# The first FFN product moved from a block of its own into the next group's attention, and the second product's parts into the routing

## The diff under test

- `att`, the attention's output, is written into `x1` itself, four tiles instead of two, and the input of the first FFN product (`n2T`) is laid into the memory of `n2`, tile by tile, in place of the memory of `q`.
- `head` has no FFN blocks any more. The 12 blocks run in seven places of the attention (FILL1), and the 24 parts of the second product after it, from `turn_nh` through the routing to the next group's values (FILL).
- ScalarE's GELU blocks and GpSimd's subtractions go between the steps of the attention accordingly; the order of VectorE's steps is changed, and its four sums of FFN and residual come later.
- The output is sent by tile, each with a semaphore of its own, and the residual waits by tile.

```diff
-        att = [space_g[:, i, 0:D] for i in range(2)]
         x1 = sb("x1", [P, TILES, D])
+        att = x1
...
-        n2T = space_q
+        n2T_all = space_n[:, :].bitcast(F16).rearrange("p (t h c n) -> p h c t n", t=TILES, h=2, c=KC)
+        n2T = [n2T_all[:, h] for h in range(2)]
+        space_t_tiles = [half_[:, :, :].rearrange("p c (t n) -> p c t n", n=P) for half_ in space_t]
...
-        FILL = [3, 3, 2, 2, 2, 2, 2, 1, 2, 1, 2, 3, 0, 0, 0, 0, 0, 6]
+        FILL1 = [2, 2, 2, 1, 1, 2, 2]
+        FILL = [2, 1, 1, 1, 1, 3, 1, 2, 4, 3, 1, 0, 0, 2, 2, 0]
...
-                sp.wait_ge(s["o_ready"], count(f, TILES, TILES))
-                sp.dma_start(of_group(out_v, f), resid[:, :, :]).then_inc(s["out_done"], 16)
+                for t in range(TILES):
+                    sp.wait_ge(s["o_ready"], count(f, TILES, t + 1))
+                    sp.dma_start(of_group(out_v, f)[:, t, :], resid[:, t, :]).then_inc(s[f"out_done{t}"], 16)
...
+                lows_of(0, 1, 2, 3, 4, 5)
+                add_x(0)
+                lows_of(6)
+                x1_norm(0)
+                add_x(1)
+                lows_of(7, 8)
+                x1_norm(1)
+                lows_of(9)
+                add_x(2)
+                lows_of(10)
+                x1_norm(2)
+                add_x(3)
+                lows_of(11)
+                x1_norm(3)
...
+                for t in range(TILES):
+                    norm(norm3, t, g, s["stats3"], s["norm3"])
...
+                for t in range(TILES):
+                    if feed:
+                        pl.wait_ge(s[f"out_done{t}"], count(g, 16, 0))
+                    pl.tensor_tensor(resid[:, t, :], hid[:, t, :], x1[:, t, :], ALU.add).then_inc(s["resid_set"], 1)
...
-                if feed:
-                    for m in range(HC):
-                        feed_hi(g - 1, m)
...
+                highs_of(0, 1)
                 expo(0)
+                highs_of(2, 3)
                 turned(0)
                 expo(1)
                 also(KC)
+                highs_of(4, 5)
                 expo(2)
                 turned(1)
                 also(KC)
+                highs_of(6)
                 expo(3)
+                highs_of(7)
                 turned(2)
                 also(KC)
+                highs_of(8, 9)
+                turned(3)
+                highs_of(10, 11)
                 normed(0)
-                turned(3)
-                transposed(nT, 0, T2_BANK[0], s["t2_ps"], g, s["nT_hi"])
                 normed(1)
-                transposed(nT, 1, T2_BANK[1], s["t2_ps"], g, s["nT_hi"])
+                transposed(space_t_tiles, 0, T2_BANK[0], s["t2_ps"], g, s["nT_hi"])
                 normed(2)
+                transposed(space_t_tiles, 1, T2_BANK[1], s["t2_ps"], g, s["nT_hi"])
+                normed(3)
...
-                    if t >= 2:
-                        dve.wait_ge(s["x1_ready"], count(g, TILES, t - 1))
-                    dve.tensor_tensor(att[t % 2].rearrange("p (h d) -> p h d", d=HD), pv[:, :, 0:HD],
+                    if feed:
+                        dve.wait_ge(s["resid_set"], count(f, TILES, t + 1))
+                    dve.tensor_tensor(att[:, t, :].rearrange("p (h d) -> p h d", d=HD), pv[:, :, 0:HD],
...
                 turned(0)
                 shift(2)
                 weighted(0)
+                shift(3)
                 turned(1)
-                shift(3)
-                sum_of(0)
+                x1_stats(0)
                 weighted(1)
-                x1_stats(0)
                 turned(2)
+                x1_stats(1)
                 weighted(2)
-                x1_stats(1)
                 turned(3)
                 x1_stats(2)
                 weighted(3)
                 also(1)
...
                 for c in range(KC):
                     k2_low(c)
+                sum_of(0)
...
                 dve.tensor_tensor(R[64:64 + GB, :], pw[64:64 + GB, :], R[64:64 + GB, :], ALU.subtract)\
                    .then_inc(s["R_lo_set"], 1)
-                sum_of(2)
+                sum_of(1)
...
                 mix_part(1)
-                sum_of(3)
...
                 y_low(0)
                 y_low(1)
+                sum_of(2)
...
                 whole(3)
+                sum_of(3)
...
             def feed2(f, t, part):
 
                 if part == 0:
-                    if t == 0:
-
-                        pe.wait_ge(s["f1_lo"], count(f, HC, HC))
                     if t < 2:
                         pe.wait_ge(s["f1_hi"], count(f, HC, HC - 1 + t))
                     else:
                         pe.wait_ge(s["o_ready"], count(f, TILES, t - 1))
+                if t == 0:
+                    pe.wait_ge(s["f1_lo"], count(f, HC, PART * (part + 1)))
...
-                    for m in range(HC):
-                        feed1(g - 1, m)
+                    pe.wait_ge(s["n2T_lo"], count(g - 1, TILES, TILES))
...
-                fill(FILL[0])
+                fill1(FILL1[0])
                 scores(0)
                 scores(1)
                 also(FFN_O, FFN_K)
-                fill(FILL[1])
+                fill1(FILL1[1])
                 turn_probs(0)
                 scores(2)
-                fill(FILL[2])
+                fill1(FILL1[2])
                 weigh(0)
                 scores(3)
+                fill1(FILL1[3])
                 turn_probs(1)
-                fill(FILL[3])
+                fill1(FILL1[4])
                 weigh(1)
-                fill(FILL[4])
                 turn_probs(2)
-                fill(FILL[5])
+                fill1(FILL1[5])
                 weigh(2)
                 turn_probs(3)
+                fill1(FILL1[6])
+                weigh(3)
+                fill(FILL[0])
                 turn_nh(0)
-                fill(FILL[6])
-                weigh(3)
+                fill(FILL[1])
                 turn_nh(1)
                 needs(FFN_V)
                 if first:
                     pe.wait_ge(s["wr_lo"], 1)
+                fill(FILL[2])
                 values2(0)
                 turn_nh(2)
-                fill(FILL[7])
+                fill(FILL[3])
                 values2(1)
...
                 keys2(0)
                 keys2(1)
+                fill(FILL[4])
...
                 keys2(2)
                 also(FFN_1)
-                fill(FILL[8])
+                fill(FILL[5])
...
+                fill(FILL[6])
                 pe.wait_ge(s["gat_lo"], count(g, 1, 1))
...
-                fill(FILL[9])
+                fill(FILL[7])
 
                 pe.wait_ge(s["qB_lo"], count(g, 1, 1))
...
                 mix(0)
                 also(FFN_1 + 2)
-                fill(FILL[10])
+                fill(FILL[8])
                 pe.wait_ge(s["p2_set"], count(g, 1, 1))
...
-                fill(FILL[11])
+                fill(FILL[9])
                 pe.wait_ge(s["p2T_lo"], count(g, 1, 1))
...
                 mix(1)
+                fill(FILL[10])
                 pe.wait_ge(s["ctx_lo"], count(g, 1, 1))
...
                     front_turns(g + 1)
-                fill(FILL[15])
+                fill(FILL[13])
                 pe.wait_ge(s["A_lo"], count(g, 1, 1))
...
-                fill(FILL[16])
+                fill(FILL[14])
                 if more:
                     front_values(g + 1)
```

More of the change, by code:

```diff
@@ L255, in gnn_ffn_kernel @@
             mix_ps sc_ps mix_read h_ready stats3 norm3 n2_ready t3_ps n2T_hi n2T_lo resid_set
-            f1_ps f1_hi f1_lo f2_ps o_ready out_done dve_step pool_step x1b_set""".split()
+            f1_ps f1_hi f1_lo f2_ps o_ready out_done0 out_done1 out_done2 out_done3 dve_step pool_step x1b_set""".split()
         s = {n: sem(n) for n in names}
@@ L473, in _ @@
             send(groups - 1)
-            sp.wait_ge(s["out_done"], 16 * groups)
+            for t in range(TILES):
+                sp.wait_ge(s[f"out_done{t}"], 16 * groups)
         @block.gpsimd
@@ L550, in both, with lows_of, add_x, x1_norm @@
                 steps.begin(g)
-                if feed:
-                    for m in range(HC):
-                        feed_lo(g - 1, m)
-                for t in range(TILES):
+                def lows_of(*blocks):
+                    if feed:
+                        for m in blocks:
+                            feed_lo(g - 1, m)
+                def add_x(t):
                     pl.wait_ge(s["xbv_set"], count(g, TILES, t + 1))
                     pl.wait_ge(s["att_ready"], count(g, TILES, t + 1))
[L557 to L562, removed]
+                    pl.tensor_tensor(x1[:, t, :], att[:, t, :], xin[:, t, :], ALU.add).then_inc(s["x1_ready"], 1)
+                def x1_norm(t):
+                    norm(norm2, t, g, s["stats2"], s["norm2"])
+                lows_of(0, 1, 2, 3, 4, 5)
[12 more added lines that the diff above has]
+                x1_norm(3)
                 for h in range(2):
@@ L583, in both @@
                 pl.wait_ge(s["x1b_set"], count(g, TILES, TILES))
-                if feed:
```

(82 more changed lines are left out.)

## The computation

```python
def layer1(x, adj):                      # 12 heads of 32
    y = layernorm(x); q, k, v = y @ Wq + bq, y @ Wk + bk, y @ Wv + bv
    s = where(adj > 0, q @ k.T / sqrt(32) + beta * adj, -9e15)
    return x + softmax(s) @ v
def layer2(x):
    h0 = LN(x, g1, b1); score = sigmoid(h0 @ Wr + br)
    chosen = topk(-score, 10)            # of 64
    attn = attention(h0)[chosen] @ Wo + bo
    pooled = sum(score / sum(score) * h0)
    mix = (h0 + score * pooled) @ Wm + bm
    h = x + where(chosen, attn, mix)
    return h + gelu(LN(h, g2, b2) @ W1 + bf1) @ W2 + bf2
```

## Baseline

| | before |
|---|---|
| time, median of 3 runs | 1975.45 us |
| profiled execution, its time and its span | 1970.08 us, 1968.3 us |
| PE busy / PEld busy | 1843.2 us (94%) / 1104.1 us |
| DVE (VectorE) busy | 1141.4 us (58%) |
| ACT (ScalarE) busy | 940.3 us (48%) |
| POOL (GpSimd) busy | 732.1 us (37%) |
| granted clock of PE, mean | 0.989 |
| one group, by VectorE's L1184 at 954.63 and again at 1072.63 us | 118.0 us |
| start to start of PE's matmuls in a row, 512 and 384 columns | 0.216 us, 0.163 us |
| smaller waits of PE in routing: L1239 for ctxT_lo, for gat_lo, for space_k; L1493 for Z | 7.5, 5.7, 5.0, 4.7 us |

### Its profile

How to read it: one execution, slowest core, us unless ns; L and a number is a source line. 1 busy time by engine, 2 the same in 40 slices (tenths; PEclk the granted TensorE clock), 3 DMA queues, 4 the chain that set the end, 5 groups by cost and what they waited for, 6 DMA issues and landing times.

```text
span 1968.3 us, 39517 instructions
## 1 busy us (share of the span) xinstructions
PE 1843.2 (94%) x14929; PEld 1104.1 (56%) x14929; DVE 1141.4 (58%) x3073; ACT 940.3 (48%) x1713; POOL 732.1 (37%) x994
## 2 busy tenths in 40 slices
PE   7789999999999999999999999999999999999988
PEld 4554656555565565656555565555656555565554
DVE  6873737647374673737547374673737557374650
ACT  3545454544545445454544545445454544545432
POOL 3433343333334333443333334333443334334312
PEclk9889999999999999999999999999999999999989
DMA  5211011101111101011101111101011101111000
GB/s 171 75 45 21 24 33 37 33 18 36 24 30 33 37 21 27 23 34 36 33 18 36 26 28 33 37 23 26 23 32 36 33 18 36 25 29 33 18 17 17
DMA packets 123085, 65.59 MB, mean 33 GB/s; under 512 B 99802, under 2 KB 122932, under 8 KB 122932
## 3 DMA queue, kind: packets, MB, share of 16 engines
q1 hardware_dynamic: 122932, 63.19, 13.1%
HBM read 25.01 MB, written 12.58 MB: 19 GB/s over the span
## 4 chain that ended last, share of the span: by engine, by line
PE 53%; DVE 29%; issue 8%; ACT 7%; POOL 2%; SPq 0%; DMA 0%; DVEq 0%; POOLq 0%; ACTq 0%
PE psum L1239 36%; PE psum L1306 5%; DVE smax L973 3%; DVE space_p L970 3%; PE psum L1538 2%; PE psum L1493 2%; DVE bn L883 2%; DVE space_g L1052 2%; DVE space_p L975 2%; PE psum L1247 2%; DVE ctxT_lo L1177 1%; PE psum L1569 1%; DVE space_u L980 1%; DVE space_u L1114 1%; DVE mv L886 1%
## 5 line engine op out<-in xcount | busy, mean ns | idle before, releaser
L504 POOL TENSOR_TENSOR hT_lo<-space_g,hT_hi 128x512 f16<-128x512 f32 x192 | 221.7, 1155 | 250.9 <-ACT hT_hi L633 250.9
L958 DVE SCALAR_TENSOR_TENSOR space_q_lo<-psum,vecs,space_q_hi 128x512 f16<-128x512 f32 x48 | 36.1, 751 | 404.8 <-ACT space_q_hi L686 404.8
L1306 PE MATMUL psum<-w_hi,hT_hi 128*128 128x384 f16 x768 | 250.9, 327 | 2.7 <-POOL hT_lo L504 2.6
L1306 PE MATMUL psum<-w_hi,hT_lo 128*128 128x384 f16 x768 | 250.3, 326 | 0.0
L1306 PE MATMUL psum<-w_lo,hT_hi 128*128 128x384 f16 x768 | 250.3, 326 | 0.0
L1239 PE MATMUL psum<-space_q_hi,w_hi 128*128 128x512 f16 x576 | 219.0, 380 | 5.1 <-ACT hT_hi L633 3.5
L557 POOL TENSOR_TENSOR x<-space_g,xin 128x384 f32<-128x384 f32 x64 | 63.9, 999 | 421.5 <-DVE space_g L991 421.5
L1239 PE MATMUL psum<-space_q_lo,w_hi 128*128 128x512 f16 x576 | 218.8, 380 | 0.0
L1239 PE MATMUL psum<-space_q_hi,w_lo 128*128 128x512 f16 x576 | 218.8, 380 | 0.0
L496 POOL TENSOR_TENSOR rstd<-ve,minus_half 128x1 f32<-128x1 f32 (+1 forms) x192 | 115.7, 602 | 219.3 <-DVE neg_mean L892 217.2
L632 ACT ACTIVATE space_g<-psum,vecs 128x512 f32<-128x512 f32 x192 | 131.9, 687 | 121.5 <-PE psum L1239 121.3
(11 more groups left out here) (243 smaller groups left out, 4368.5 us busy)
## 6 DMA issues: line engine op xcount, KB each, us to landing
vB<-space_v SPq DMA_DIRECT2D x256, 49.5 KB, 2.0
xin<-x_dram SPq DMA_DIRECT2D x16, 768.0 KB, 4.6
kB<-space_k SPq DMA_DIRECT2D x256, 48.0 KB, 2.0
out_dram<-resid SPq DMA_DIRECT2D x16, 768.0 KB, 3.4
hT_hi<-L_ffn_W_dram SPq DMA_DIRECT2D x4, 576.0 KB, 4.1
adj_in<-adj_dram SPq DMA_DIRECT2D x16, 128.0 KB, 4.4
hT_lo<-L_ffn_W_dram SPq DMA_DIRECT2D x3, 576.0 KB, 3.9
hT_hi<-L_gnn_Wv_dram SPq DMA_DIRECT2D x1, 576.0 KB, 5.9
```

The source lines that it names most:

```text
L504: pl.tensor_tensor(hT[1][:, m, :], gel[m % 2][:, :], hT[0][:, m, :], ALU.subtract)\
L1306: last = pe.matmul(bank(6 + t % 2, width=D), hT[a][:, m, t * P:(t + 1) * P], w_2[b][:, m, :], start=(n == 0), stop=(n == 3 * HC - 1))
```

## Forecast, written ahead of the run

The prediction took TensorE, busy 94% of the span, to bound the kernel. Routing waits (-52), tail (-2) and attention waits (+36) summed to about -18 us, giving 1957 us, range 1918 to 1989 us.

## Timing with the edit

New time over old: 0.978, so faster.

The changed kernel takes 1932.63 us (median of 4 runs, 1926.25 to 1933.68) against 1976.16 us (1975.20 to 1977.56, 4 runs): a ratio of 0.978, with a 95% interval of 0.9764 to 0.9797. It is 43.5 us faster. The profiled execution took 1933.27 us; that of before lay at 1970.08 us, 6 us under its median, so the two traces differ by 36.8 us of span.

What follows compares the result with a forecast made beforehand.

Steps and rivals of the forecast that it cites:

- The routing's waits: TensorE's waits in the routing, 3.5 us a group: some 52 of 56 us over all groups were to go.
- The table loads and the attention: In the attention, eight more ScalarE loads a group (10 us); TensorE's waits grow 2.4 us in each of 15 groups, 36 us.
- -52 - 2 + 36, about -18 us: Whole kernel: 52 us of routing waits and 2 us of tail won, 36 us given back in the attention.
- The tail: At the kernel's end, sending the output by tile may save 2 us.

## Afterwards

### Why the prediction had the direction and not the size

**The main cause.** The change is faster because the 24 parts of the second FFN product now stand at the routing's waits, where eight stood before, while the 12 blocks of the first take their place in the attention. A group at full clock went from 117.90 to 114.85 us. With the parts' numbers in the routing alone put back, the kernel took 2026.6 us, 94 us more than the changed kernel's 1932.6 us, and the routing's waits were back. With the blocks in one piece again and the parts left in the routing it took 2148 us. Neither half won alone, in the form in which it was run; it is an exchange.

**The routing's waits: right.** The prediction let some 52 of 56 us go, about 3.5 us a group. Seven waits of 0.3 to 0.9 us, 3.7 us a group in all, are gone.

**The table loads and the attention: right in size, incomplete in cause.** Eight loads of 1.28 us more in a group came (152 in the trace against 32). The prediction let TensorE's waits in the attention grow by 2.4 us a group; they went from 1.4 us (0.8, 0.3 and 0.3) to 3.7 us (2.2 and 1.5). It put them first of all down to ScalarE's loads. They are one of two limits: with Exp in place of GELU and so no loads, a wait of 2.2 us remained, since VectorE takes the last tile's shift (mask, maximum and subtraction ahead of the exponential) before the second tile's turned, that is transposed, probabilities. With Exp alone the kernel took 1933.9 us, no less than the changed one; with that order turned round as well 1882.6 us, 50 us less; with the order turned round alone 1955.0 us, 22 us more. These times are not those of the two limits alone. At full clock and undisturbed a group took 114.85 us in the changed kernel, 113.07 with Exp and 112.58 with both, so the loads are the larger limit. In the two runs with one limit taken away a subtraction of that shift also met one of GpSimd and took 1.96 and 1.75 us where it takes 0.96 alone, and the granted clock fell in ten of 14 groups; with both taken away neither happened.

**The step that failed: "-52 - 2 + 36, about -18 us".** Its terms took the listed idle time as the whole price of a wait and left TensorE's busy time as it was. In idle time the sum was near: at full clock a group lost 1.37 us of it, 19 us over 14 groups, where -52 + 36 makes 16. But each wait costs more than its idle time. The changed kernel's timeline of TensorE shows it at its longest one (start, duration, instruction, idle time before it):

```profile
1453.20 0.38 PE L1267 MATMUL psum<-space_n,w_lo 128*128 128x512 f16 x1
1455.79 0.76 PE L1459 MATMUL psum<-vB,space_u 128*64 128x66 f16 x36 [2.21 <-DVE space_u L1006]
```

The ends of matmuls are modelled in the profile, so the starts decide. In a row such matmuls start 0.22 us apart. Here the next starts 2.59 us later, so the wait cost 2.37 us, while 2.21 are listed: the last matmul's duration of 0.38 us is counted as busy, though in a row the next would have started after 0.22. The Trainium skill ("TensorE: Matmul & The Clock Gate", section "Step-by-step: what each phase is for") says that one matmul's drain overlaps the next one's fill, and that an isolated matmul cannot hide it. By that, the trace agrees: 0.16 us of the 0.38 show only ahead of a gap.

A group had ten listed waits before and has three now, seven fewer, about 1.1 us at 0.16 each. TensorE's busy time fell by 1.68 us a group at full clock for the same 926 matmuls (112.77 to 111.09), and rose again by 1.62 us when the parts' numbers in the routing were put back and its waits with them. Over 14 groups 1.68 us are 23.5 us, more than the whole forecast of 18. Counted from start to start in the two groups, the listed waits make up 1.14 us of the 1.68, and two gaps before the change that were too short to be listed 0.33 us; the last 0.2 us stay open.

**What the sum left out on the other side: the clock.** At full clock throughout, 14 groups of 3.05 us less would have won 42.7 us; in the traces they win 35.6. Eight of the 14 had a granted clock of 0.99 and took 115.6 us on the mean, the six at full clock 115.0, which gave back some 5 us. The other 2 us are differences among the groups: the last of before took 116.88 us and not 117.90, and some of the changed kernel at full clock took up to 115.35. With 2.4 us won in the tail and 1.2 lost up to the second group's sum the traces differ by 36.8 us. The medians differ by 43.5, because the profiled execution of before was 6 us faster than its median. The time of that kernel goes with its mean granted clock (1971.8 us at 0.989, 1977.9 at 0.985; the profiled one had 0.989); in which stage the slower ones lose it no trace shows.

**The tail: near, and small.** The prediction gave sending by tile 2 us. Behind the last group's sum the trace wins 2.4 us. The last store was issued 3.8 us before the end (1964.47 of 1968.3) and is now issued 2.35 us before it (1929.15 of 1931.5): 1.5 us. No run takes the sending by itself.

### What to carry to other kernels

Work that fills one engine's waits was worth most here where the waits are many and short: move big independent blocks into the stage that keeps all engines busy, and cut the small parts up for the long chain of little waits. Price a wait on TensorE at its idle time and the duration that the last matmul before it shows beyond the usual distance between starts, then multiply by how many go. Where two functions of ScalarE with different tables take turns, count the loads, but look whether another engine's order holds the same stage. When an instruction moves, look at what it then runs beside: a subtraction of 0.96 us took 1.75 beside one of GpSimd, and made a change of order cost that would by estimate have been free.

### What the runs showed of the hardware

The granted clock of TensorE halves for a few microseconds after one longer wait, and not each time. The changed kernel's windows around its wait of 2.2 us, in a group where the clock fell (columns as above):

```profile
991.00:993.00 2.00, 0.10 (x1) 0.00 (x0) 1.97 (x4) 1.97 (x4) 0.01 (x1) 1.00 0.00 0
993.00:995.00 2.00, 1.68 (x39) 1.65 (x40) 1.35 (x9) 1.99 (x2) 1.92 (x3) 0.60 0.00 0
995.00:997.00 2.00, 2.00 (x9) 1.21 (x8) 0.43 (x1) 1.97 (x4) 1.13 (x2) 0.54 0.23 51
997.00:999.00 2.00, 2.00 (x11) 0.91 (x10) 0.63 (x1) 1.91 (x4) 1.16 (x1) 1.00 0.23 51
```

And the same wait in a group where it stayed:

```profile
1454.00:1456.00 2.00, 0.21 (x13) 0.24 (x15) 2.00 (x3) 1.97 (x4) 0.53 (x1) 1.00 0.00 0
1456.00:1458.00 2.00, 2.00 (x45) 1.54 (x38) 1.26 (x8) 1.97 (x3) 1.87 (x4) 1.00 0.05 11
```

TensorE was idle for 2.2 us in both; in the first it then ran near 0.5, that is at 1.2 instead of 2.4 GHz, for some 3 us. So it went in eight of the 14 inner groups, with the same wait of 2.2 us in all but the last of the 14 (2.0 us). Before the change no wait of an inner group was longer than 0.9 us, and the clock stood at 1.00 in every one. With Exp in place of GELU, where the wait was 2.2 to 3.2 us, it fell in ten of the 14; with the order turned round as well, where no wait was longer than 1.4 us, in none.

A subtraction of VectorE (128x768, f32) and one of GpSimd (128x512, f32 to f16) that met did not run side by side at their usual length: one of the two was made longer. With Exp in place of GELU they started within 0.01 us of each other in all 15 groups with an FFN: in 12 VectorE's took 1.96 us for 0.96 and ended 0.81 us after GpSimd's, in three GpSimd's took 1.98 us for 1.16 and ended 1.02 us after VectorE's. With the order alone turned round, GpSimd's started 0.22 us earlier in all 15, and VectorE's took 1.75 us and ended again 0.81 us after it.

A table load took 1.28 us, and 1.32 us lay between the end of the activation before it and the start of the next (in the kernel with the order alone turned round, 1003.65 and 1004.97). The Trainium skill ("ScalarE: Activation LUTs", section "What ACT_TABLE_LOAD costs") gives 1283 ns for the load, as here, and 1380 ns of drain besides. By that a switch would take about 2.66 us; the rows here show 1.3 us in all, and the measurement decides.
